# A new order of work from linear to cross attention, and down weights scaled by two engines

### Which function is being tuned?

```python
def layer(x, ctx, pos):
    # linear attention, 32 heads of 64
    q, k, v = relu(proj(ln(x), Wq)), relu(proj(ln(x), Wk)), proj(ln(x), Wv)
    kv = einsum('bhsd,bhse->bhde', k, v)
    out = einsum('bhsd,bhde->bhse', q, kv) / clip(einsum('bhsd,bhd->bhs', q, k.sum(2)), 1e-6, None)
    x = x + out @ Wo + bo
    # cross attention, 32 heads of 16, context of 256 features
    q, k, v = ln(x) @ Wq, *split(ctx @ Wkv)
    q, k = axial_rope(q, pos), axial_rope(k, pos)
    x = x + softmax(q k / 4) v @ Wout + bout
    # feed-forward, 1408 wide; 4-bit weights with a scale for each group of 128
    gate, up = split(ln(x) @ dequant(gate_up).T)
    y = (silu(gate) * up) @ dequant(down).T
    return x + y / sqrt(mean(y * y) + 1e-6)
```

### What does the change do?

In the linear tail: the context of block 1 is turned and split and its K projected; the rounding of the identity matrix and K's slots of block 0 are made there. Steps of cross attention now begin at 0; in place of step -1 each of three engines has a written head. TensorE turns K of block 0 into the banks `ps_t` before it waits for the last add of the linear stage, and block 2's context and K are done in the head, ahead of step 0. Table loading for the exponential is started by a small activation in the head. The statistics of blocks 4 to 15 are spread in pieces over steps 0 and 1. In the feed-forward stage, for chunks 4 to 10, two of the four tiles of down weights are scaled by ScalarE and two by GpSimd.

```diff
--- before.py
+++ after.py
@@ -368,7 +368,9 @@
         attention.copy_k(act, 0)
         attention.x_high(act, 0)
         high_o(TOTAL - 1, 1)
+        attention.ctx_high(act, 1, 1)
         attention.copy_q(act, 0)
+        attention.copy_k(act, 1)
     @block.tensor
     def _(pe):
@@ -492,8 +494,10 @@
         attention.project_k(pe, 0, 0)
         attention.turn_x(pe, 0)
         turn_o(TOTAL - 1, 1)
+        attention.turn_ctx(pe, 1, 1)
         project_o(TOTAL - 2, 0, wo[1])
         attention.project_q(pe, 0, range(4))
+        attention.project_k(pe, 1, 1)
         project_o(TOTAL - 1, 1, wo[1])
     @block.vector
@@ -610,8 +614,13 @@
         low_o(TOTAL - 1, 1)
         attention.x_low(dve, 0)
         add_y(TOTAL - 2, NB - 2)
+        attention.ctx_low(dve, 1, 1)
         attention.normalise(dve, 1)
+        attention.round_identity(dve)
+        dve.wait_ge(attention.slots_set, 6)
+        attention.fill_slots(dve, "k", 0, 0)
         attention.rotate_first_q(dve)
+        attention.copy_tables(dve, 1)
         add_y(TOTAL - 1, NB - 1)
     return attention
@@ -686,6 +695,7 @@
         self.max_cols = sb("max_cols", [2 * H, P], F32R)
         self.ident_r = sb("ident_r", [P, P], F32R)
         self.inv_sum = sb("inv_sum", [P, H // 2, 1], F32)
+        self.table_touch = sb("table_touch", [P, 1], F32)
         self.attn = sb("attn", [P, H, HD], F32)
         self.attn_cols = [sb(f"attn_cols{s}", [P, KT, P], F32R) for s in "hl"]
@@ -936,8 +946,6 @@
         project, turn, attend, finish = self.stages(s)
         l, m, n, o = s + 2, s + 1, s - 1, 1 - p
-        if isinstance(s, int) and s == -1:
-            self.turn_ctx(pe, l, p)
         if attend:
             self.logits(pe, s, p, 3)
         if finish:
@@ -947,6 +955,7 @@
             self.turn_q(pe, m, o, 0)
         if project:
             self.turn_x(pe, l)
+        if project and not (isinstance(s, int) and s == 0):
             self.project_k(pe, l, p)
         if turn:
             self.turn_k(pe, m, o, 0)
@@ -1041,14 +1050,16 @@
     def copy_q_cols(self, act, m, p, j):
         act.wait_ge(self.q_turned, done(4 * m + j))
         act.wait_ge(self.logits_t_done, done(4 * m - 8 + j))
-        act.activation(self.q_cols[p][:, 4 * j:4 * j + 4, :], self.ps_s[:, :].rearrange("p (i t) -> p i t", i=4),
+        bank = self.first_bank("q", j) if isinstance(m, int) and m == 0 else self.ps_s[:, :]
+        act.activation(self.q_cols[p][:, 4 * j:4 * j + 4, :], bank.rearrange("p (i t) -> p i t", i=4),
                        ACT.Copy).then_inc(self.q_cols_done, 1)
     def copy_k_cols(self, act, m, p, j):
         bank = self.ps_x if isinstance(m, int) and m == self.NB - 1 and j < 3 else self.ps_s
         act.wait_ge(self.k_turned, done(4 * m + j))
         act.wait_ge(self.logits_t_done, done(4 * m - 8 + j))
-        act.activation(self.k_cols[p][:, 4 * j:4 * j + 4, :], bank[:, :].rearrange("p (i t) -> p i t", i=4),
+        bank = self.first_bank("k", j) if isinstance(m, int) and m == 0 else bank[:, :]
+        act.activation(self.k_cols[p][:, 4 * j:4 * j + 4, :], bank.rearrange("p (i t) -> p i t", i=4),
                        ACT.Copy).then_inc(self.k_cols_done, 1)
     def copy_max(self, act, m):
@@ -1074,6 +1085,10 @@
         act.wait_ge(self.out_done, done(n - 1))
         act.activation(self.attn_cols[0][:, :, :], self.ps_x[:, :].rearrange("p (k t) -> p k t", k=self.KT),
                        ACT.Copy).then_inc(self.attn_hi, 1)
+    def load_exponential(self, act):
+        act.activation(self.table_touch[:, :], self.ones[:, :], ACT.Exp)
     def output_weight_high(self, act):
         act.wait_ge(self.w_in[2], 16)
@@ -1094,8 +1109,6 @@
     def scalar_step(self, act, s, p):
         project, turn, attend, finish = self.stages(s)
         l, m, n, o = s + 2, s + 1, s - 1, 1 - p
-        if isinstance(s, int) and s == -1:
-            self.ctx_high(act, l, p)
         if finish:
             self.exponential(act, n, 2)
             self.copy_out(act, n, 0)
@@ -1144,7 +1157,7 @@
     def normalise(self, dve, m):
         at = slice(m, m + 1) if isinstance(m, int) else bass.ds(m, 1)
         row = self.x[:, at, :].rearrange("p b d -> p (b d)")
-        early = isinstance(m, int) and m < 4
+        early = isinstance(m, int) and m < 5
         dve.wait_ge(self.rstd_done, 1 + m // 2 if early else 4)
         dve.wait_ge(self.x_turned, done(m - 1))
         dve.tensor_scalar(self.normed[:, :], row, self.mean_var[:, at, 0:1].rearrange("p b e -> p (b e)"),
@@ -1247,29 +1260,43 @@
     def vector_step(self, dve, s, p):
         project, turn, attend, finish = self.stages(s)
+        first, second = [isinstance(s, int) and s == i for i in range(2)]
         over = not isinstance(s, int) or s >= 2
         l, m, n, o = s + 2, s + 1, s - 1, 1 - p
         if over:
             self.add_output(dve, n - 1)
-        if project:
+        if project and not first:
             self.ctx_low(dve, l, p)
+        if first:
+            self.row_statistics(dve, 4, 7)
         if attend:
             self.maxima(dve, s, 3)
             self.split_max(dve, s)
+        if second:
+            self.row_statistics(dve, 9, 10)
+            self.variances(dve, 2)
+            self.row_statistics(dve, 10, 13)
         if over:
             self.measure_output(dve, n - 1)
         if project:
             self.x_low(dve, l)
         if finish:
             self.scale_heads(dve, n, 0)
+        if second:
+            self.row_statistics(dve, 13, 16)
+            self.variances(dve, 3)
         if project:
             self.copy_tables(dve, l)
+        if first:
+            self.output_weight_low(dve)
         if turn:
             self.maxima(dve, m, 0)
         if project:
             if not isinstance(s, int) or l + 1 < self.NB:
                 self.normalise(dve, l + 1)
+            if first:
+                self.row_statistics(dve, 7, 9)
             self.fill_slots(dve, "k", l, p)
         if turn:
@@ -1321,6 +1348,9 @@
         dve.wait_ge(self.first_parts, 1)
         dve.tensor_tensor(self.rotated["q"][:, :], by_cos, by_sin, ALU.add).then_inc(self.q_rotated, 1)
+    def round_identity(self, dve):
+        dve.tensor_copy(self.ident_r[:, :], self.ident[:, :]).then_inc(self.ident_made, 1)
     def add_bias(self, pool, m):
         at = slice(m, m + 1) if isinstance(m, int) else bass.ds(m, 1)
         row = self.x[:, at, :].rearrange("p b d -> p (b d)")
@@ -1335,7 +1365,7 @@
     def run(self, block):
         NB, H, HD = self.NB, self.H, self.HD
-        FIRST, LOOPS = range(-1, 2), (NB - 6) // 2
+        FIRST, LOOPS = range(0, 2), (NB - 6) // 2
         LAST = range(2 + 2 * LOOPS, NB - 2)
         linear_over = done(self.linear_steps - 1)
@@ -1398,26 +1428,30 @@
                 pool.memset(k_slots[:, :, 3 * HD + 2:self.SLOT].bitcast(F32), 0.0).then_inc(self.slots_set, 1)
             invert(0)
             self.rotate(pool, "k", 0)
+            self.rotate(pool, "k", 1)
+            invert(1)
+            self.rotate(pool, "q", 1)
             pool.wait_ge(self.linear_y_added, linear_over)
-            self.add_bias(pool, 0)
             pool.memset(self.max_turn[:, 2 * H:].bitcast(F32), 0.0).then_inc(self.const_set, 1)
             for i in range(2):
                 pool.memset(self.values[i][:, :, HD:HD + 1], 1.0).then_inc(self.const_set, 1)
                 pool.memset(self.values[i][:, :, HD + 1:32], 0.0).then_inc(self.const_set, 1)
-            for l in range(1, 4):
+            for l in range(2):
+                self.add_bias(pool, l)
+            for l in range(2, 4):
+                self.pool_step(pool, l)
                 invert(l)
-                self.pool_step(pool, l)
             with pool.Fori(2, NB // 2) as i:
                 for p in range(2):
                     self.pool_step(pool, i * 2 + p)
         @block.scalar
         def _(act):
-            act.wait_ge(self.linear_y_added, linear_over)
+            self.scalar_head(act)
+            self.output_weight_high(act)
+            self.load_exponential(act)
             for s in FIRST:
                 self.scalar_step(act, s, s % 2)
-                if s == -1:
-                    self.output_weight_high(act)
             with act.Fori(1, LOOPS + 1) as i:
                 for p in range(2):
                     self.scalar_step(act, i * 2 + p, p)
@@ -1427,19 +1461,10 @@
         @block.vector
         def _(dve):
-            dve.wait_ge(self.linear_y_added, linear_over)
-            dve.tensor_copy(self.ident_r[:, :], self.ident[:, :]).then_inc(self.ident_made, 1)
-            dve.wait_ge(self.slots_set, 6)
-            for w in "qk":
-                self.fill_slots(dve, w, 0, 0)
-            self.variances(dve, 1)
+            self.vector_head(dve)
+            dve.wait_ge(self.const_set, self.CONSTS)
             for s in FIRST:
                 self.vector_step(dve, s, s % 2)
-                if s < 1:
-                    self.variances(dve, s + 3)
-                if s == -1:
```

(103 more changed lines are left out.)

### Where does the old version spend its time?

How to read it: one execution, slowest core, us unless ns; L and a number is a source line. 1 busy time by engine, 2 the same in 40 slices (tenths; PEclk the granted TensorE clock), 3 DMA queues, 4 the chain that set the end, 5 groups by cost and what they waited for, 6 DMA issues and landing times.

```text
span 1565.2 us, 25722 instructions
## 1 busy us (share of the span) xinstructions
PE 1514.0 (97%) x9310; PEld 1243.3 (79%) x9310; DVE 827.3 (53%) x1782; ACT 571.6 (37%) x1095; POOL 511.3 (33%) x367
## 2 busy tenths in 40 slices
PE   6999999999999999999999879999999989999998
PEld 5888888888888888888888657777777667888886
DVE  4643343333333333333333676666666798676767
ACT  4331222221211121121222245656565656444443
POOL 2431204004004021040040354444344858364643
PEclk9999999999999999999999979999999999999999
DMA  5110100101001001001000100000000000000001
GB/s 168 55 54 1 55 1 2 54 0 55 1 2 55 1 1 54 2 13 49 1 1 1 41 8 7 9 8 8 8 5 8 14 11 4 1 1 28 9 19 55
DMA packets 35327, 34.00 MB, mean 22 GB/s; under 512 B 12163, under 2 KB 27538, under 8 KB 35222
## 3 DMA queue, kind: packets, MB, share of 16 engines
q1 hardware_dynamic: 35222, 32.60, 6.5%
HBM read 27.87 MB, written 4.19 MB: 20 GB/s over the span
## 4 chain that ended last, share of the span: by engine, by line
PE 92%; DVE 4%; issue 2%; DMA 1%; ACT 1%; SPq 0%; POOL 0%; DVEq 0%; ACTq 0%; POOLq 0%
PE c_ps_g L2055 9%; PE a_kv_ps L50 8%; PE a_kv_ps L52 8%; PE a_kv_ps L51 8%; PE c_ps_y L2071 7%; PE a_q_ps L50 4%; PE a_q_ps L52 4%; PE a_q_ps L51 4%; PE a_last_ps L50 4%; PE a_last_ps L52 4%; PE a_last_ps L51 4%; PE a_kvm_ps L404 4%; PE a_num_ps L413 4%; PE b_ps_s L851 3%; PE b_ps_x L50 2%; PE b_ps_t L888 2%
## 5 line engine op out<-in xcount | busy, mean ns | idle before, releaser
L534 DVE COPY a_kv_diag<-a_kvm_ps 64x130 f32<-64x130 f32 x256 | 74.3, 290 | 480.7 <-PE a_kvm_ps L404 478.9
L2148 DVE SCALAR_TENSOR_TENSOR c_acc<-c_ps_g,c_gu_s,c_acc 128x512 f32<-128x512 f32 x264 | 191.6, 748 | 65.1 <-ACT c_acc L2122 34.3
L313 ACT ACTIVATE a_k_rows<-a_kv_ps 128x256 f32<-128x256 f32 x128 | 49.1, 384 | 401.2 <-PE a_kv_ps L52 401.2
L276 POOL TENSOR_TENSOR a_odd<-raw,ones 128x1024 fp32r<-128x1024 f32 (+1 forms) x12 | 29.3, 2477 | 271.0 <-PE a_last_ps L52 271.0
L557 DVE TENSOR_TENSOR x<-x,a_last_ps 128x512 f32<-128x512 f32 x128 | 87.9, 687 | 32.9 <-PE a_last_ps L52 32.5
L50 PE MATMUL a_kv_ps<-even,a_h_colsh 128*128 128x512 f32 x256 | 103.3, 403 | 0.0
L328 ACT ACTIVATE a_q_cols<-a_q_ps 128x512 f32<-128x512 f32 x64 | 38.2, 598 | 178.2 <-PE a_q_ps L52 178.2
L52 PE MATMUL a_kv_ps<-even,a_h_colsl 128*128 128x512 f32 x256 | 101.9, 398 | 0.0
L51 PE MATMUL a_kv_ps<-even,a_h_colsh 128*128 128x512 f32 x256 | 101.5, 397 | 0.0
L2055 PE MATMUL c_ps_g<-even,c_w_gu 128*128 128x512 f32 x288 | 92.7, 405 | 9.1 <-DVE c_acc L2148 2.9
L50 PE MATMUL a_kv_ps<-a_odd,a_h_colsh 128*128 128x512 f32 x256 | 100.1, 391 | 0.0
(11 more groups left out here) (392 smaller groups left out, 3980.3 us busy)
## 6 DMA issues: line engine op xcount, KB each, us to landing
raw<-in_L_attn_Wk SPq DMA_DIRECT2D x8, 512.0 KB, 4.8
raw<-in_L_attn_Wv SPq DMA_DIRECT2D x8, 512.0 KB, 6.2
raw<-in_L_attn_Wq SPq DMA_DIRECT2D x8, 512.0 KB, 3.7
raw<-in_L_attn_Wo SPq DMA_DIRECT2D x8, 512.0 KB, 6.7
x<-in_x SPq DMA_DIRECT2D x3, 1024.0 KB, 11.1
out_x<-x SPq DMA_DIRECT2D x3, 1024.0 KB, 4.2
normed<-in_ctx SPq DMA_DIRECT2D x16, 128.0 KB, 2.1
raw<-in_L_xattn_Wq SPq DMA_DIRECT2D x1, 1024.0 KB, 5.5
```

The costliest lines, as they stand in the source:

```text
L534: ins = dve.tensor_copy(kv_diag[p][at, :, AUG * e:AUG * (e + 1)], kvm_ps[at, 0:PAIRS * 2 * AUG].rearrange("p (j e) -> p j e", j=PAIRS) [:, ...
L2148: dve.scalar_tensor_tensor(acc, self.psum("group", n, q), self.gu_s[:, a, n % self.C, k:k + 1], acc, ALU.mult, ALU.add).then_inc(self.summ ...
```

### What were the times without the change?

| | us |
|---|---|
| median of 3 runs | 1566.43 |
| lowest, highest | 1565.66, 1566.47 |
| the profiled execution | 1567.11 |
| its span | 1565.2 |
| TensorE busy | 1514.0 |
| VectorE busy | 827.3 |
| ScalarE busy | 571.6 |
| GpSimd busy | 511.3 |

### Did it help?

Change in run time: -0.57%.

The changed kernel took 1557.03 us, the median of four runs (1555.11 to 1561.0), against 1566.05 before (the median of the three runs given above and one more): 9.0 us less, a ratio of 0.9943 (95% interval 0.9925 to 0.9961). These four runs spread over 5.9 us, where the four of before spread over 0.8; in later sessions the kernel before spread as widely. Ten runs of the changed kernel in two sessions fall on two levels: 1555.0, 1555.1, 1555.6, 1555.7, 1556.0 at a mean granted clock of 0.992 to 0.994, and 1558.4, 1560.4, 1560.6, 1561.0, 1561.5 at 0.988 to 0.990. The one of 1558.4 lies between them by its time, and is put with the upper level for its clock (0.989). A second profile, of the unchanged file on the lower level (1555.95 us, span 1553.8), is read beside it.

What follows compares the result with a forecast made beforehand. The prediction took TensorE to be held up in the seam by the order of work: some 10 idle us and 3 of clock loss, 13 together, plus 0 to 1 us in feed-forward, would give 1553 us, from 1546 to 1561.

Steps and rivals of the forecast that it cites:

- The idle time: Seam, 880 to 940 us: some 10 of TensorE's 16.6 idle us were expected to go.
- the wait of 5.5 us: Seam, 910 to 915: product of block 2's context waits for its low part, said to stand behind statistics of six blocks.
- The clock term: Seam, 880 to 940: of 5 to 6 us estimated lost to the lower clock, 3 were expected to go.
- the 13 forecast: Seam: expected gain of some 10 idle us and 3 of clock loss, 13 us together.
- VectorE's 41.4 us of work: Seam: VectorE keeps this work, so the seam can shrink to little below it even when perfectly packed.
- The split of the down weights: Feed-forward: two tiles moved for seven chunks take about 10 us off GpSimd; expected gain between 0 and 1 us.
- The feared slower side: ScalarE, 0.5 us later in seven steps, holds banks back and the clock stays low longer: 1571 us; slower given 0.03.

### Why the forecast of 1553 us had the direction right and the gain too large

**The main cause is the new order of work in the seam between linear and cross attention, which took away half of TensorE's idle time there.** From 880 to 940 us TensorE was idle 16.6 us before and 8.2 after, and over the whole span its idle time fell from 51.2 to 41.7 us. Two moves make up that order. One brings work ahead of the linear stage's last add: block 1's context and K, block 0's K slots and their first turns, which fill the 2.4 us in which TensorE waited for that add. The other takes block 2's context and K in a written head, ahead of step 0, and its wait of 5.5 us for the low part of the context is 0.5 after.

**How the gain divides between the two moves is open within a range.** With the first move taken back, and all else of the change kept, the kernel took 1563.39 us (ratio to the kernel before 0.9975, interval 0.9959 to 0.9992): 5 to 6 of the 9 us were gone. At a mean clock of 0.992 or 0.993 its runs took 4 to 5 us more than the changed kernel's. But in its profiled execution idle time from 880 to 960 was 10.7 us, only 2.5 more than after the change, and the rest went along with a lower clock: by an estimate from busy time and granted clock some 13 us were lost there to the lower clock, against 10.5 in one profiled execution of the changed kernel and 7.3 in another. So the first move is worth 2.5 us by idle time and up to 6 by the run times. The second, with what else the change does in the seam, is left with 3 us of time, and with 5.9 of the 8.4 idle us; that is found by taking away the rest, not by a run of its own. Spreading the statistics alone, in the old order, took 1566.96 us (ratio 1.0007, interval 0.9996 to 1.0018): nothing. Putting them back into two blocks in the new order took 1557.79 us, within 1 us of the changed kernel's medians (1557.03 in four runs, 1558.18 in six) and 2 us over its faster runs.

**The idle time was sized nearly right.** The prediction had TensorE lose some 10 of the 16.6 idle us between 880 and 940. The changed kernel's ten runs fell half and half on two levels, 1558.4 to 1561.5 (the upper) and 1555.0 to 1556.0 (the lower), and one execution of each was profiled. In these 60 us idle time fell by 8.4 us on the upper level and 8.6 on the lower, over the whole span by 9.5 and 9.7, of which 1.2 on the lower is a transfer at the start of the kernel that came earlier. The prediction put the wait of 5.5 us down to the statistics of six blocks. These took 3.65 us of VectorE, but the low part of the output weights, 2.28 us, stood ahead too, in the trace of before:

```profile
907.70 3.65 DVE L1690 BATCH_NORM_STATS2 stats<-x 128x6 f32<-128x512 f32 x6
...
912.00 2.28 DVE L1235 TENSOR_TENSOR b_wol<-b_more,b_woh 128x2048 fp32r<-128x2048 f32 x1
914.20 0.42 DVE L1166 TENSOR_TENSOR b_ctx_cols0l<-b_ps_c,b_ctx_cols0h 128x256 fp32r<-128x256 f32 x1
```

With the statistics spread, in the old order, 2.5 us of the wait stayed.

**The clock term was the step that failed.** The prediction let 3 us of clock loss in the seam go, and gave no ground for it. It had estimated that loss at 5 to 6 us. Busy time times what the granted clock lacks of 1, summed over the stretches of 5 us from 880 to 940, gives 7.1, so the loss was larger than it said, and it did not shrink. From 880 to 960 the same estimate gives 10.5 us on the upper level and 7.3 on the lower, and from 1180 to 1360, where the feed-forward weights are decoded, 4.5 and 2.8 us, where it was 2.8. Nor did TensorE's whole busy time for the same matmuls fall by 3 us: it was 1514.0 before, and is 1517.5 and 1512.3. The kernel before had part of its slow clock in the hole from 910 to 915, where TensorE was busy 0.33 us at 0.50 of the full clock, and there it cost nothing. Now both executions are at 0.50 from 900 to 910, and TensorE is busy there, 7.9 us: the mean clock of the lower level is better than before (0.992 for 0.990), and yet no less is lost. On the lower level the gain, 11.4 us of span, is near the 13 forecast, 1.2 of it from the transfer at the start; on the upper it is 6.0, and the median lies between. The gain that came is the idle time's, and how near the median lies to the forecast owes in part to how many of the four executions fell on the lower level, which the prediction did not foresee.

What set the level is not shown. The Trainium skill, "TensorE: Matmul & The Clock Gate", section "Part 1: The HAM clock gate (the "warmup" mystery)", says of a kernel's start that the activity monitor runs free of the kernel, and that the same kernel therefore gets its full clock after more matmuls in one run than in another. If that holds later in a kernel too, executions of one file would differ as these do: from 940 to 950 the granted clock was 0.66 in one and 1.00 in the other. No run here shows that this is the reason.

**A better clock in the seam did not give the 3 us in the one execution that had it.** With eleven matmuls added in the head's holes, the profiled execution had a mean granted clock of 0.97 from 880 to 940 instead of 0.86, and lost from 880 to 960, by the same estimate, 1.6 us to the clock instead of 7.3. Block 0's maxima came 1.8 us earlier and the last block's 2.2, but the run took 1556.09 us, no less than the changed kernel's faster runs. The eleven matmuls take some 2.6 us themselves, and in the decoding part TensorE waited 1.8, 1.8 and 1.0 us for low parts of down weights for which it had waited 0.3, 0.3 and 0.4. The prediction said that VectorE's 41.4 us of work limit the seam. VectorE's share of those 60 us is now 50.1: the same work ends sooner, so more of it falls into the stretch, and some of it became longer. From 900 to 910 it was busy 9.80 us at the lower clock and 9.93 at the better one, so there was little room for TensorE to gain; that this is what held the gain down is argued, not shown.

**The split of the down weights was judged right.** It was given 0 to 1 us, since TensorE's longest wait for a low part of down weights was 1.8 us. That wait is 1.8 us after the change too. With GpSimd scaling all tiles again the kernel took 1556.82 us, on levels of 1554.4 and 1559.2 to 1559.6, no slower than the changed one. GpSimd lost 9.5 us of busy time (511.3 to 501.8), but TensorE's waits had not named it before.

**The feared slower side did not come.** It was that ScalarE, later by 0.5 us in seven steps, would hold banks back. ScalarE's 14 tiles added 0.56 us of busy time to each of seven chunks, and the kernel without them was no faster beyond the spread.

### What carries over to other kernels?

At a seam, look for what TensorE can do before the last result of the old stage is added, and reorder the whole seam rather than repair its longest wait alone: that alone, by spreading the statistics, gave nothing here, as other work and other waits for the same busy VectorE stood right by it. Count idle time and busy time apart when a change is judged, and look at where each falls. Between two executions of one file idle time differed by 0.2 us (by 1.2 at the start alone), while the busy time of the same matmuls moved by 5 us with the clock, more than half of what the whole change gave. A gain forecast from the clock needs a ground and a condition: that the slow stretches fall on busy time, and that what follows has room to move up.

### What did the runs show of the hardware that was not expected?

The same file ran on two levels some 5 us apart. In the two profiled executions (mean clock 0.989 and 0.992, spans 5.4 us apart) busy time times what the granted clock lacks of 1 gives 3.2 us more on the upper level in the seam and 1.7 in the decoding part, and a transfer at the start came 1.2 us later. The kernel before spread from 1564.95 to 1569.49 in 15 runs of one session and from 1562.73 to 1572.05 in 14 of another, without such a gap.

VectorE's instructions took more than twice as long where the change set GpSimd's rotation beside them. The first filling of the q slots, before the change and then after it:

```profile
886.92 0.68 DVE L1184 CAST b_q_slots<-raw 128x1024 fp32r<-128x1024 f32 x1
887.64 0.69 DVE L1186 TENSOR_TENSOR b_q_slots<-raw,b_q_slots 128x512 fp32r<-128x512 f32 x1
```

```profile
887.13 1.50 DVE L1197 CAST b_q_slots<-raw 128x1024 fp32r<-128x1024 f32 x1
...
888.04 1.74 POOL L1328 TENSOR_TENSOR raw<-raw,b_tables_now 128x512 f32<-128x512 f32 x1
...
888.66 1.66 DVE L1199 TENSOR_TENSOR b_q_slots<-raw,b_q_slots 128x512 fp32r<-128x512 f32 x1
```

and in the changed kernel with the linear tail put back as before, where the same rotation comes later:

```profile
887.25 0.69 DVE L1188 CAST b_q_slots<-raw 128x1024 fp32r<-128x1024 f32 x1
...
887.97 0.69 DVE L1190 TENSOR_TENSOR b_q_slots<-raw,b_q_slots 128x512 fp32r<-128x512 f32 x1
...
891.89 1.29 POOL L1318 TENSOR_TENSOR raw<-raw,b_tables_now 128x512 f32<-128x512 f32 x1 [10.44 <-ACT raw L1028]
```

Before, GpSimd had nothing to do there, since block 1's rotation started at 896.2; after, it rotates from 886.8 on. The two instructions grew from 1.37 to 3.16 us together, and GpSimd's own beside them to 1.74 from 1.29. With the tail put back the rotation starts at 891.9, and the two take 0.69 us each, as before the change. The Trainium skill, "SBUF — State Buffer", section "Terms", says that VectorE and GpSimd share a pair of ports that one of them holds for a whole instruction, while the other is blocked; these rows agree. What the longer instructions cost the kernel is not shown: TensorE waited 0.9 us for this first filling, and had waited 0.8 before the change.
